# Second attention of a four-part transformer kernel: VectorE copies three of every four turned heads, ScalarE one

**Profiler page.** How to read it: one execution, slowest core, us unless ns; L and a number is a source line. 1 busy time by engine, 2 the same in 40 slices (tenths; PEclk the granted TensorE clock), 3 DMA queues, 4 the chain that set the end, 5 groups by cost and what they waited for, 6 DMA issues and landing times. The chain is left out here.

```text
span 4460.4 us, 82347 instructions
## 1 busy us (share of the span) xinstructions
PE 3700.5 (83%) x24792; PEld 2578.8 (58%) x24792; DVE 3094.0 (69%) x7735; ACT 2163.1 (48%) x5272; POOL 1074.6 (24%) x573
## 2 busy tenths in 40 slices
PE   6999999999999479889488787888888778389888
PEld 3555555555555268888344444555544445378887
DVE  3665566555655679888167777777777777488887
ACT  3655565555656223333065555666555557233332
POOL 0000000000000045554212323333223323245544
PEclk8998899888989689999678877888788878699999
DMA  3323232332323100000133433333333333101000
GB/s 64 46 33 52 33 47 33 42 44 36 45 33 43 46 17 14 14 14 19 59 46 52 62 52 47 47 50 59 47 51 58 54 55 53 62 19 37 29 28 24
DMA packets 131735, 185.99 MB, mean 42 GB/s; under 512 B 14102, under 2 KB 79766, under 8 KB 130838
## 3 DMA queue, kind: packets, MB, share of 16 engines
q1 hardware_dynamic: 131526, 183.90, 24.5%
HBM read 45.97 MB, written 28.84 MB: 17 GB/s over the span
## 5 line engine op out<-in xcount | busy, mean ns | idle before, releaser
L371 ACT ACTIVATE a_probs<-a_probs,a_negmax 128x128 f32<-128x128 f32 (+3 forms) x1024 | 570.5, 557 | 583.0 <-DVE a_negmax L293 582.3
L293 DVE CUSTOM_DVE_ANT_0 a_probs<-a_mask,a_score 128x128 f32<-128x128 f32 (+3 forms) x1024 | 494.0, 483 | 463.9 <-PE a_score L442 448.9
L450 PE MATMUL a_turned<-ident,a_probs 128*128 128x128 f32 x2560 | 524.5, 304 | 15.1 <-DVE a_pT L302 14.8
L1589 DVE SCALAR_TENSOR_TENSOR b_u<-b_sinb,b_score 128x512 f32<-128x512 f32 x512 | 341.6, 682 | 254.2 <-ACT b_sinb L1697 250.4
L442 PE MATMUL a_score<-a_stack 48*128 48x128 f32 (+3 forms) x1024 | 434.6, 425 | 55.3 <-DMA a_stack<-a_part 55.3
L1027 PE MATMUL f_y_bank<-f_wdT,f_hqT 128*128 128x256 f32 x1536 | 392.7, 410 | 79.4 <-ACT f_hqT L965 79.4
L1697 ACT ACTIVATE b_sinb<-b_score 128x512 f32<-128x512 f32 x512 | 295.7, 598 | 277.9 <-DVE b_u L1589 166.1
L1704 ACT ACTIVATE b_u<-b_u,b_negmax 128x512 f32<-128x512 f32 x512 | 366.0, 716 | 121.2 <-DVE b_negmax L1597 120.9
L1833 PE MATMUL b_turned<-ident,b_u 128*128 128x128 f32 x2048 | 350.4, 298 | 85.7 <-DVE b_pT L1603 65.8
L1597 DVE CUSTOM_DVE_ANT_0 b_u<-b_u,b_score 128x512 f32<-128x512 f32 x512 | 339.1, 682 | 118.5 <-PE b_score L1824 116.9
L450 PEld LDWEIGHTS a_turned<-ident,a_probs 128*128 128x128 f32 x2560 | 283.9, 144 | 183.1 <-issue 112.9
(11 more groups left out here) (226 smaller groups left out, 6977.0 us busy)
## 6 DMA issues: line engine op xcount, KB each, us to landing
a_stack<-a_part SPq DMA_DIRECT2D x384, 128.0 KB, 5.4
b_stack<-b_part SPq DMA_DIRECT2D x192, 256.0 KB, 7.9
xs<-in_x_dram SPq DMA_DIRECT2D x16, 512.0 KB, 8.1
x_before_b<-xs SPq DMA_DIRECT2D x16, 512.0 KB, 2.9
b_xin<-x_before_b SPq DMA_DIRECT2D x16, 512.0 KB, 7.5
b_xres<-x_before_b SPq DMA_DIRECT2D x16, 512.0 KB, 3.8
x_after_b<-b_xres SPq DMA_DIRECT2D x16, 512.0 KB, 2.9
xs<-x_after_b SPq DMA_DIRECT2D x16, 512.0 KB, 4.1
```

Of the source, the lines that this page charges most:

```text
L293: dve.tensor_tensor_reduce(out=probs[:, n % 2, j, 0:keys(n)], in0=mask_of(n), in1=score[j][:, 0:keys(n)], scale=-1.0, scalar=3.0e38, op0=A ...
L371: act.activation(probs[:, n % 2, j, 0:keys(n)], probs[:, n % 2, j, 0:keys(n)], ACT.Exp, bias=negmax[:, n, j:j + 1], scale=-1.0, accum_out= ...
L450: m = nc.tensor.transpose(turned[j % 2][:, u, :], probs[:, n % 2, j, u * P:(u + 1) * P], ident[:])
L1589: dve.scalar_tensor_tensor(out=u[:, g, j, :], in0=sinb[:, i % 2, :], scalar=10.0, in1=score[j][:], op0=ALU.add, op1=ALU.mult).then_inc(s_u, 1)
```

**Old kernel.**

| | us |
|---|---|
| median of 3 runs | 4470.7 (4470.6 to 4488.35) |
| the profiled execution, its own time | 4462.15 |
| its span, first to last instruction | 4460.4 |
| attention B: first score to last score | 2279.3 to 3803.9 |

**Reference program.**

```python
dots = einsum('bnsq,bntq->bnst', qq, kq)                       # 8 heads, 8 features
fid = dots / maximum(qn[..., :, None] * kn[..., None, :], 1e-08)
qw = fid * (1.0 + 0.1 * sin(fid * pi))
cw = einsum('bnsd,bntd->bnst', Q, K) / sqrt(32)
probs = softmax(0.5 * qw + 0.5 * cw)
heads = einsum('bnst,bntd->bnsd', probs, V)
```

**Modification.** The copy of head 3 of each group goes from ScalarE to VectorE. The second bank, `turned[1]`, is then emptied by ScalarE for head 1 and by VectorE for head 3. VectorE counts 24 copies for a sequence and ScalarE 8, and all waits on the two counts are rewritten to that.

```diff
             def move_turned(s, n, j):
                 dve.wait_ge(s_turn, 32 * s + 4 * n + j + 1)
                 wait(dve, s_pv, 8 * s + n - 1)
-                dve.tensor_copy(pT[:, n % 2, j, :, :], turned[0][:]).then_inc(s_mv_v, 1)
+                dve.tensor_copy(pT[:, n % 2, j, :, :], turned[j % 2][:]).then_inc(s_mv_v, 1)
...
-                        if has(s) and 1 <= n <= B_GROUPS and j in (0, 2):
+                        if has(s) and 1 <= n <= B_GROUPS and j in (0, 2, 3):
                             move_turned(s, n - 1, j)
...
-                        if has(s) and 1 <= n <= B_GROUPS and j in (0, 2):
-                            move_turned(s, n - 1, j + 1)
+                        if has(s) and 1 <= n <= B_GROUPS and j == 0:
+                            move_turned(s, n - 1, 1)
...
                 if b != "S":
-                    turned_before = 16 * (min(s, SEQS - 1) + 1 if isinstance(s, int) else s + 1)
-                    wait(pe, (s_mv_v, s_mv_a)[int(b[1])], turned_before)
+                    wait(pe, s_mv_v, 24 * (min(s, SEQS - 1) + 1 if isinstance(s, int) else s + 1))
...
                 pe.wait_ge(s_prob, 32 * s + 4 * n + j + 1)
-                wait(pe, (s_mv_v, s_mv_a)[j % 2], 16 * s + 2 * n + j // 2)
+                if j == 3:
+                    pe.wait_ge(s_mv_a, 8 * s + n + 1)
+                else:
+                    wait(pe, s_mv_v, 24 * s + 3 * n + (-1, 0, 1)[j])
...
             def weigh(s, n):
                 c, t = group(n)
-                pe.wait_ge(s_mv_v, 16 * s + 2 * n + 2)
-                pe.wait_ge(s_mv_a, 16 * s + 2 * n + 2)
+                pe.wait_ge(s_mv_v, 24 * s + 3 * n + 3)
+                pe.wait_ge(s_mv_a, 8 * s + n + 1)
```

**After the run.** Slower: a run takes 2.0% more time than it did.

The changed kernel takes 4563.31 us (median of 10 runs, 4558.22 to 4583.35), the kernel before 4478.29 on the same chip (10 runs, 4442.09 to 4506.55). The ratio is 1.0197 with a 95% interval of 1.0166 to 1.0227: 88 us slower, 74 to 102. The forecast was 4541, 70 us more, with a range from 4490 to 4590.

The account below looks back on a forecast made before the run. A chain of waits, not a full engine, was taken to bound the kernel: a TensorE-VectorE loop in slots 1 to 7, then slot 8 to K0. 15 sequences x 4.5 us plus 2.7 gave +70 us, 4541 on the median, range 4490 to 4590.

Parts of the forecast that it names:

- The copies: 8 a sequence move: 0.60 us each added on VectorE; on ScalarE 0.58 us each removed, worth nothing in slots 1 to 7.
- The waits: TensorE's turning waits for VectorE's copy, 84.5 + 65.8 us before; predicted to grow to much more than 150 us.
- The loop in slots 1 to 7: TensorE and VectorE wait on each other; 0.38 us longer in slots 2, 3, 5, 6; `total_max` (7, 3) 2.7 us late.
- The two slots in which VectorE is full: Slots 4 and 7, where the added copy counts whole, 0.60 us each, together 1.2 us a sequence.
- Turning (7, 1): Slot 8: waits for VectorE's copy behind the statistics and last `total_max`; 5.1 us late, TensorE's idle growing by 2.4 us.
- three cases: K0's end in slot 8: 2.2 us late at 2.4 GHz, 5.8 at 1.2 GHz, 5.1 or 8.7 if the clock falls early.
- rival 4: TensorE's clock also falls in slots 2 to 7 from 0.4 us more waiting each: some +240 us, 4710; chance 0.05.
- relief of ScalarE: Third copy hidden in slots 1 to 7, slot 8 gains, clock no longer falls: 58 us faster, 4412; chance 0.04.
- the two cancel: Slots 1 to 7 lose 2.7 us, slot 8 gives back 1.4 and part of the clock: 4456 to 4490; chance 0.08.
- The clock low to K0: Clock falls early in each sequence's slot 8 and stays low to K0: 134 us slower, 4605; chance 0.08.
- The clock low in slots 2 to 7: TensorE waits 0.4 us more in each slot and its clock falls there: some +240 us, 4710; chance 0.05.
- The rule of occupancy: Relieve the engine with highest occupancy, here VectorE; the change loads it by 16 x 8 x 0.60 = 77 us, slower.

Follow-up runs that it names:

- groups 6 and 7 alone: The change for groups 6 and 7 only, ScalarE copying head 3 of groups 0 to 5 as before: 4510.86 us, ratio 1.0114 to the kernel before.
- the two runs: Kernel before plus a VectorE addition nobody waits for in step 3 of slots 1 to 8: 4490.92 us; with six small memsets instead: 4480.11 us.
- two fillers: The change plus two matmul calls nobody uses in TensorE's idle ahead of turning (7, 1): 4543.08 us; with four: 4568.39 us.

**Why the prediction was right, and where it was off.**

The forecast's mechanism came about, and its direction; its size was 18 us short of 88.

- **The copies.** 0.60 us each on VectorE, from 2860.12 to 2860.73, as taken. On ScalarE the removed copies gained nothing in the slots.
- **The waits.** The prediction named 84.5 + 65.8 us for TensorE's wait; they are one wait in two kinds of rows, and their sum of 150 is no time. The rows of matmuls alone, 65.8 us before and 107.0 after, say the same of the direction.
- **The loop in slots 1 to 7.** From the copy's start to the turning 0.74 us, as taken. Measured from `total_max` (0, 3) (2882.71 before, 2848.78 after), `total_max` (n, 2) of slots 2 to 7 is 0.51, 0.92, 1.52, 2.01, 2.42 and 3.03 us late. The two slots in which VectorE is full cost 0.60 and 0.61 for 0.60. The other four cost 1.8 together where I had 4 x 0.38 = 1.5. `total_max` (7, 3) is 3.0 late for 2.7, on the mean 3.2. The mean holds the falls of the clock in slot 6: without those sequences it is 2.5 late. The 0.51 of slot 2 is not the copy's alone, as the clock comes back from 1.2 GHz in slot 1 at another time in each sequence, and over all of them `total_max` (2, 2) is no later than before.
- **Turning (7, 1).** An idle of 2.37 us for 2.4, and the turning 5.5 us later for 5.1; the 0.4 is the 0.3 of the slots and little else. The reason, the copy behind the statistics, is borne out by groups 6 and 7 alone, which make Q0 3.1 us late with `total_max` (7, 3) in its place, and by the statistics moved on the change.
- **The clock.** The step that was mis-sized. I had three cases and took 4.5 us between their ends, near the one in which the clock falls ahead of (7, 1) and is back by the end, 5.1. The clock did fall there in ten of fourteen sequences, and in the other four it had fallen in slot 6, which I had left to rival 4. `weigh` of group 7 came 6.6 us late in the sequence shown, for 5.1, as Q0 and all behind it had been held up by the slow `weigh` ahead, and on the mean K0's end is 6.0 and the placing 5.9 late. 0.6 of it comes back between the placing and the next N0; 5.3 a sequence are left.
- **The sum.** 15 x 5.3 + 3 = 82 us by the intervals, 88 by the runs. The range's upper end, 4590, was to be the middle between 5.8 and 8.7 us a sequence; that middle gives 4582.
- **ScalarE's split of Q0** waits 1.82 us for TensorE. I had 0.7; it is the same slow `weigh`.

The rivals: *relief of ScalarE* and *the two cancel* are out, as the kernel is 88 us slower and the turning's matmuls wait 41 us more for VectorE's copies. *The clock low to K0* had its first half (it fell ahead of (7, 1)), but of the first fourteen sequences Q0 in slot 8 took at most 2.11 us in eight, 2.36 in one and 3.20 to 3.53 in five, where before it took 1.98 in all of them; and K0 took 3.78 us in the sequence shown and under 2.5 in twelve of the fourteen. So the clock came back in most cases. *The clock low in slots 2 to 7* is out at its price of 240 us, but not as a mechanism: in six sequences the clock fell in slot 6, where before it never fell in slots 3 to 7. A count of slow turnings over the whole trace (some 70 in both) hides this, as most of them stand in slot 1. The Trainium skill ("TensorE: Matmul & The Clock Gate", HAM oscillation) describes a clock that goes down and comes back with repeated idle; the trace agrees for slot 8 of the sequence shown, where `weigh` took 1.94 us, Q0 1.98 (full speed) and the next `weigh` 1.71.

The rule of occupancy from the Trainium skill ("Perfetto Trace Analysis", Identifying the Most-Contended Engine) gave an estimate of 77 us, nearer to the 88 than mine, but by a reason that the runs don't bear out: head 1 in place of head 3 has the same 128 copies more on VectorE and costs 0.3%, and half of their time in memsets shows no cost.

What stays open: why a copy in slot 5 costs 0.5 us and not 0.4; what a load of exactly 0.60 us a slot would cost if nobody waited for it (0 to 21 us by the two runs, which don't settle it); what makes the clock fall in slot 6 in some sequences; and the clock's share beyond 20 to 30 us.

**What to carry to other kernels.**

Before moving an operation to another engine, look at what stands ahead of it in that engine's order and who waits behind it: the engine that frees a buffer for TensorE pays by its position in the queue, and the same load as another head's copy cost a sixth, and ahead of one `total_max` a third. Look for the one slot in a sequence where a long block of other work (here the statistics) stands ahead of such an operation; moving that block into a wait that exists anyway gave 1.1% on the kernel before, more than any division of the copies. And where TensorE's idle grows, price what follows it at both clocks, and read every sequence and not one: the same idle was followed by either.

**What the runs showed of the hardware.**

- In the changed kernel VectorE's copies of turned banks took 680 to 693 ns throughout, also beside GpSimd, where in another run the addition with both operands in SBUF went from 0.69 to 2.34 us.
- A float32 matmul with 512 columns left two records of 592 ns each; four records took 1.98 us, so two fillers took 2 us and four took 4.
- The length of one idle did not decide TensorE's clock. Behind 2.37 us ahead of turning (7, 1) the next `weigh` and Q0 were in part at 1.2 GHz in ten sequences (granted clock 0.50 in the one shown) and both at 2.4 GHz in four; behind 1.68 us at the same place, seven and seven. In slot 6 the clock fell in six sequences behind idles of 1.20 and 0.31 us, and stayed in the others with the same idles.
- Six memsets of 42 columns in a row occupied VectorE for 0.3 us, though each is recorded with 93 ns.
